# Moving the skip projection of a four-layer graph network from the node stage into the edge passes

## The chip, the cores and the metric

The kernel runs on one core of a Trainium2 chip. The metric is device time in microseconds (us) of one execution; lower is better. Engines are named as in the profile: PE (TensorE matmuls), PEld (its weight loads), DVE (VectorE), ACT (ScalarE), POOL (GpSimd), SP (the queue that issues most transfers).

## The reference, cut to what matters

Four graph layers run over 3125 nodes of 256 features and 53125 edges sorted by destination. Layers 0 to 2 are not touched. The fourth one is two graph attentions in a row, each of this form:

```python
def _transformer_conv(x, src, dst, edge_attr, Wq, bq, Wk, bk, Wv, bv, We, be, Ws, bs):
    q = (x @ Wq + bq).reshape(n, H, C)          # H = 4 heads, C = 64
    k = (x @ Wk + bk).reshape(n, H, C)
    v = (x @ Wv + bv).reshape(n, H, C)
    e = (edge_attr @ We + be).reshape(-1, H, C)
    alpha = einsum('ehc,ehc->eh', q[dst], k[src] + e) / sqrt(C)
    ...
    out = segment_sum((v[src] + e) * softmax_over_dst(alpha)[..., None], dst)
    return out.reshape(n, H * C) + x @ Ws + bs
h = relu(_transformer_conv(x, ..., Wq1, ..., bs1))
out = _transformer_conv(h, ..., Wq2, ..., bs2)
x = _layernorm(x + out)
```

The term `x @ Ws + bs` is the skip row of a node; the change is about where it is computed.

## The kernel before, in words

Nodes are held as 25 tiles of 128 rows (`NT`), in 5 groups of 5 (`NG`, `GRP`). Edges are held as 440 tiles of 128 edges (`ET`), taken as 220 pairs; 4 pairs are a chunk (`NH` = 55 chunks), 8 pairs a softmax batch. The program is a list of phases with a barrier after each. Five matter here:

- `finish2` ends layer 2 and runs `Projection(scope, 1, X, None)`. PE turns each node tile (`turn`, L1504, two 128x128 transposes), ACT copies it to `xT` (`take_turned`, L1523), and PE multiplies it by the four weights q, k, v, s side by side in `wq`: for each tile four matmuls of 512 columns (`products`, L1515), into two banks, with three tiles of banks in rotation. DVE takes the banks (`take`): q into `H` (L1540), k and v into `kv` (L1541, L1544), the skip rows into `skip` (L1546). SP stores `kv` to `kv_tab` and `skip` to `skip_tab`. POOL zeroes `acc`, a group at a time.
- `attend(1)` is the pass over the edges. A step p works on several pairs at once. PE makes the edge terms of pair p + 6, ahead of time (`edge_terms`, L1926), the queries of pair p + 1 (`queries`, L1937), and adds pair p - 12 into its nodes (`scatter`, L1955). DVE multiplies by the queries (L1783), reduces (L1789), runs a softmax batch during four of eight steps, and adds the products to `acc` (`add_window`, L1831). ACT fills the edge terms into the ring `t_kv` (L1876, L1877), makes one-hot matrices (L1886, L1888) and weighs two of the four heads (L1909). POOL gathers the rows of `kv_tab` into the same ring, with an add.
- Two pairs in eight, those with p % 8 equal to 4 or 6, are `plain`: their edge terms are not made six steps ahead but one step ahead. So the last edge terms of chunk 2k + 1 (pairs 8k + 4 to 8k + 7) are those of pair 8k + 6, at step 8k + 5, and the first ones of chunk 2k + 3 are those of pair 8k + 13, at step 8k + 7.
- SP loads for each chunk the turned edge attributes `aT` (512 KB, L1750) and the destination places `lo_b` (256 KB, L1753). Both have three buffers. The load of `aT` for chunk g waits until the edge terms of chunk g - 3 are all made. All these loads stand in one queue in program order.
- `between` makes relu of the first attention, projects it with the second weights, and adds `x` and the bias in `xr_b` to its skip rows (`Projection(scope, 2, H, xr)`); `attend(2)` is the second pass and `last_rows` the end.

The order on every engine is the order in which the code is written; no scheduler moves anything. An engine executes its own instructions in that order, so one that waits holds up all behind it. The functions that the change touches:

Of the kernel before, what the change touches and what calls it, by code (L numbers as in the profile page):

```python
# [60 lines left out]
def graph_layers(nc, a, out):  # L61
    ctx = ExitStack()
    with ctx:
# [37 lines left out]
        attrT_tab = dram("attrT_tab", [ED, EA * P])  # L101
        attr = a["edge_attr_128"]
# [1358 lines left out]
        class Projection:  # L1461


            def __init__(self, scope, layer, rows, onto):
                ln = str(layer)
                self.layer, self.rows, self.onto = ln, rows, onto
# [3 lines left out]
                self.wq = held(scope, f"wq{ln}", [P, 2, 1024])  # L1470
                self.b_all = held(scope, f"b_all{ln}", [P, 1024])
                self.b_e = held(scope, f"b_e{ln}", [P, F])
                self.xT = held(scope, f"xT3{ln}", [P, 4, 2, P])
                self.kv = held(scope, f"kv{ln}", [P, 2, GRP, KVW])
                self.skip = held(scope, f"skip{ln}", [P, 2, GRP, F])

            def load(self, sp):
                for n, letter in enumerate("qkvs"):
                    sp.dma_start(self.wq[:, :, n * F:(n + 1) * F], a[f"L3_gnn_W{letter}{self.layer}"].rearrange("(k p) f -> p k f", p=P)).then_inc(self.ld_w, 16)
                    sp.dma_start(self.b_all[:, n * F:(n + 1) * F], a[f"L3_gnn_b{letter}{self.layer}"].unsqueeze(0).broadcast_to([P, F])).then_inc(self.ld_w, 16)  # L1480
# [3 lines left out]
            def store_tiles(self, sp, i, tab):  # L1484
                for t in range(i * GRP, (i + 1) * GRP):
                    sp.wait_ge(self.mm_taken, 2 * (t + 1))
                    sp.dma_start(kv_tab[t * P:(t + 1) * P, :], self.kv[:, i % 2, t % GRP, :]).then_inc(self.out_done[i % 2], 16)
                    sp.dma_start(tab[t * P:(t + 1) * P, :], self.skip[:, i % 2, t % GRP, :]).then_inc(self.out_done[i % 2], 16)

            def store(self, sp, i, tab):  # L1490
                sp.wait_ge(self.mm_taken, (i + 1) * GRP * 2)
                sp.dma_start(table_rows(kv_tab, i), self.kv[:, i % 2, :, :]).then_inc(self.out_done[i % 2], 16)
                sp.dma_start(table_rows(tab, i), self.skip[:, i % 2, :, :]).then_inc(self.out_done[i % 2], 16)

            def stored(self, sp):
                for u in range(2):
                    groups = (NG + 1 - u) // 2
                    sp.wait_ge(self.out_done[u], (groups + (GRP - 1) * (u == (NG - 1) % 2)) * 32)
# [8 lines left out]
            def products(self, pe, t):  # L1507
                if t == 0:
                    pe.wait_ge(self.ld_w, 160)
# [9 lines left out]
            def take_turned(self, act, t):  # L1519
                act.wait_ge(self.xt_ready, t + 1)  # L1520
                if t >= 4:
                    act.wait_ge(self.mm_ready, 2 * (t - 3))
                nc.scalar.copy(self.xT[:, t % 4, :, :], PS[6 + t % 2][:, 0:2 * P].rearrange("p (k c) -> p k c", k=2)).then_inc(self.xt_taken, 1)  # L1523

            def begin(self, dve, step):
                b_all = self.b_all
                dve.wait_ge(self.ld_w, 160)
# [5 lines left out]
            def take(self, dve, t):  # L1533
                i, n = t // GRP, t % GRP
                b_all = self.b_all
                if n == 0 and i >= 2:
                    dve.wait_ge(self.out_done[i % 2], i // 2 * 32)
# [6 lines left out]
                nc.vector.tensor_tensor(by_head(self.kv[:, i % 2, n, F:KVW])[:, :, 0:C3], by_head(vs[:, 0:F]), by_head(b_all[:, 2 * F:3 * F]), ALU.add)  # L1544
                more = b_all[:, 3 * F:4 * F] if self.onto is None else self.onto[:, i % 2, n, :]
                nc.vector.tensor_tensor(self.skip[:, i % 2, n, :], vs[:, F:512], more, ALU.add).then_inc(self.mm_taken, 1)  # L1546
# [7 lines left out]
        def finish2():  # L1554
            h_ready, n_ready, t_ask, t_ready, var_ready, std_ready, f_ready, x_ready, x_out, dv, ac = [
                sem("f2_" + n) for n in "h_ready n_ready t_ask t_ready var_ready std_ready f_ready x_ready x_out dve act".split()]
            with ExitStack() as scope:
# [3 lines left out]
                pr = Projection(scope, 1, X, None)  # L1561
                acc_zero = sem("f2_acc_zero")
                with nc.Block() as block:
                    @block.gpsimd
                    def _(pool):
                        for i in range(NG):
                            pool.wait_ge(h_ready, i + 1)
                            nc.gpsimd.memset(group(acc, i), 0.0).then_inc(acc_zero, 1)
# [113 lines left out]
                    def _(sp):  # L1682
                        pr.load(sp)
                        for i in range(NG):
                            sp.wait_ge(x_ready, i + 1)
                            sp.dma_start(table_rows(x_tab, i), group(X, i)).then_inc(x_out, 16)
                            if i >= 1:
                                pr.store(sp, i - 1, skip_tab)
                        pr.store_tiles(sp, NG - 1, skip_tab)
# [24 lines left out]
        def attend(layer):  # L1714
            tag = f"t{layer}"
            names = "lo_in0 lo_in1 lo_in2 at_in0 at_in1 at_in2 oht_ready oh_ready e_ready filled q_ready q_used sums_done msg_ready act_ready products added zeroed k_added v_added dve act".split()
            (lo_in0, lo_in1, lo_in2, at_in0, at_in1, at_in2, oht_ready, oh_ready, e_ready, filled, q_ready, q_used, sums_done, msg_ready, act_ready,
             products, added, zeroed, k_added, v_added, dv, ac) = [sem(f"{tag}_{n}") for n in names]
            lo_in, at_in = (lo_in0, lo_in1, lo_in2), (at_in0, at_in1, at_in2)
            edge_pairs, place = edge_order()  # L1720
            with ExitStack() as scope:
# [3 lines left out]
                aT = held(scope, f"{tag}_aT", [ED, 3, HB * P])  # L1725
                oh = held(scope, f"{tag}_oh", [P, 2, HB, P])
                ohT = held(scope, f"{tag}_ohT", [P, 2, HB * P])
                lo_b = held(scope, f"{tag}_lob", [P, 3, HB * P], BF16)
                sm = RunningSoftmax(scope, f"{tag}s", H3, None)
                with nc.Block() as block:  # L1730
# [15 lines left out]
                    def _(sp):  # L1746
                        for g in range(NH):
                            if g >= 3:
                                sp.wait_ge(e_ready, max(place[p] for p in range(4 * (g - 3), 4 * (g - 2))) + 1)
                            sp.dma_start(aT[:, g % 3, :], attrT_tab[:, g * HB * P:(g + 1) * HB * P]).then_inc(at_in[g % 3], 16)  # L1750
                            if g >= 3:
                                sp.wait_ge(oht_ready, g - 2)
                            sp.dma_start(lo_b[:, g % 3, :], lo_tab[g * HB * P:(g + 1) * HB * P].unsqueeze(0).broadcast_to([P, HB * P])).then_inc(lo_in[g % 3], 16)  # L1753
# [399 lines left out]
```

## Time and profile before

| what | value |
|---|---|
| median of 3 runs | 4012.09 us (4008.14 to 4012.2) |
| the profiled execution, its own time | 4010.13 us |
| its span in the profile | 4008.3 us |
| mean granted clock of PE over the span | 0.842 of full speed |
| busy share of the span: PE, DVE, POOL, ACT | 76%, 71%, 63%, 50% |
| node stages with a projection (`finish2`, `between`) | 132 us and 112 us |
| edge passes of the fourth layer (`attend(1)`, `attend(2)`) | 834 us and 838 us |

Busy shares are means over stages that differ, so each stage is read by itself. "Idle before" in a row is the time for which the engine had nothing to run before that instruction, and the name behind it is the instruction that ended that. A matmul of 32-bit data stands in the trace as two records, each with a weight load of its own. Rows of a timeline can overlap a little, since an instruction's duration counts its way through the engine; the distance from one start to the next is what it costs in a full queue.

### The profile page before, as it was taken

To read this page: it belongs to the slowest core of one execution; us is meant where nothing else is said; L and a number is where in the kernel's file an instruction comes from. 1 tells how busy PE (TensorE), PEld (TensorE's weight loads), DVE (VectorE), ACT (ScalarE), POOL (GpSimd) and SP (SyncE) were. 2 spreads that over 40 slices of the span, in tenths; PEclk is the share of its full clock that TensorE was granted. 3 is DMA by queue.
4 is the path that set the end of the run, shared out by engine and by line. 5 is a ranking of instruction groups with operands and counts; after the bars stand their busy time and mean duration, and the time that the engine had idled before them with its cause. 6 is when DMAs were issued, how large, how long until landed. Compare 5 with 4: busy or idle time off the path is not lost. (4 is left out here: it accounts for less than half of the span.)

```text
span 4008.3 us, 53382 instructions
## 1 busy us (share of the span) xinstructions
PE 3052.3 (76%) x11623; PEld 2127.5 (53%) x11623; DVE 2832.1 (71%) x7343; ACT 1996.9 (50%) x5861; POOL 2545.2 (63%) x2236
## 2 busy tenths in 40 slices
PE   5676763777778837878858788888888688888883
PEld 4444542444444525555534666666753466666662
DVE  4556556555553637777764899999986599999996
ACT  3444553111111423333342678787871378787885
POOL 4777772777772047777701888878840688777870
PEclk7777775999998956666669899999989899999996
DMA  4655444777775135444515999999954899999992
GB/s 142 137 131 131 133 127 108 235 230 228 232 230 127 57 101 133 132 133 132 115 41 168 200 216 200 213 194 213 198 111 151 198 205 208 198 206 202 208 195 77
DMA packets 368822, 661.09 MB, mean 165 GB/s; under 512 B 62674, under 2 KB 165059, under 8 KB 368516
## 3 DMA queue, kind: packets, MB, share of 16 engines
q0 software_dynamic: 176384, 406.78, 48.9%
q1 hardware_dynamic: 188020, 247.08, 19.6%
q10 hardware_dynamic: 4112, 3.83, 0.3%
q8 instruction: 110, 1.80, 0.2%
q14 instruction: 196, 1.61, 0.1%
HBM read 582.15 MB, written 75.33 MB: 164 GB/s over the span
## 5 line engine op out<-in xcount | busy, mean ns | idle before, releaser
L1743 POOL DMA_INDIRECT t_kv<-kv_tab,srcT x664 | 1033.5, 1557 | 364.0 <-ACT t_kv L1877 183.0
L1328 POOL DMA_INDIRECT grow<-h_tab,srcT x440 | 418.8, 952 | 198.4 <-issue 102.3
L1955 PE MATMUL bank<-t_kv,t_oh 128*128 128x260 f32 x1760 | 491.5, 404 | 66.6 <-ACT t_oh L1888 62.0
L484 POOL DMA_INDIRECT grow<-h_tab,srcT x440 | 420.2, 955 | 164.3 <-issue 96.6
L783 POOL DMA_INDIRECT grow<-x_tab,srcT x440 | 416.4, 946 | 153.5 <-issue 96.6
L1926 PE MATMUL bank<-we,t_aT 128*128 128x256 f32 x1760 | 498.3, 420 | 19.1 <-DMA t_aT<-attrT_tab 17.4
L1937 PE MATMUL bank<-H,t_ohT 128*128 x1760 | 481.0, 398 | 19.2 <-DVE t_ks L1783 19.2
L1909 ACT ACTIVATE t_kv<-t_kv 128x64 f32<-128x64 f32 x1760 | 461.6, 333 | 0.4 <-DVE t_kv L1799 0.4
L918 PE MATMUL bank<-grow,oh 128*128 128x272 f32 x880 | 299.4, 449 | 136.7 <-DMA grow<-x_tab,srcT 85.6
L1831 DVE TENSOR_TENSOR acc<-acc,bank 128x260 f32 x880 | 361.6, 411 | 57.9 <-PE bank L1955 53.0
L1955 PEld LDWEIGHTS bank<-t_kv,t_oh 128*128 128x128 f32 x1760 | 317.4, 195 | 156.2 <-ACT t_oh L1888 81.3
L1457 PE MATMUL bank<-grow,oh 128*128 128x257 f32 x880 | 372.7, 575 | 34.4 <-ACT grow L1426 34.4
L1937 PEld LDWEIGHTS bank<-H,t_ohT 128*128 128x128 f32 x1760 | 348.6, 201 | 75.0 <-issue 23.5
L1926 PEld LDWEIGHTS bank<-we,t_aT 128*128 128x128 f32 x1760 | 347.7, 205 | 76.1 <-DMA t_aT<-attrT_tab 19.1
L831 DVE TENSOR_TENSOR acc<-acc,bank 128x272 f32 x440 | 192.1, 437 | 271.3 <-PE bank L918 237.0
L634 PE MATMUL bank<-grow,oh 128*128 128x258 f32 x880 | 330.1, 541 | 45.5 <-DVE acc L556 37.1
L1783 DVE TENSOR_TENSOR t_ks<-t_kv,bank 128x512 f32<-128x512 f32 x440 | 298.5, 678 | 71.9 <-DMA t_kv<-kv_tab,srcT 49.3
L866 ACT COPY aT<-bank 128x512 f32<-128x512 f32 x110 | 64.4, 585 | 484.1 <-PE bank L891 481.4
L1886 ACT ACTIVATE t_oh<-iota_n,dlocT 128x128 f32<-128x128 f32 x880 | 303.5, 394 | 0.0
L634 PEld LDWEIGHTS bank<-grow,oh 128*128 128x128 f32 x880 | 229.5, 276 | 123.9 <-ACT grow L609 67.7
L1457 PEld LDWEIGHTS bank<-grow,oh 128*128 128x128 f32 x880 | 228.7, 284 | 93.7 <-ACT grow L1426 51.9
L918 PEld LDWEIGHTS bank<-grow,oh 128*128 128x128 f32 x880 | 152.6, 204 | 235.8 <-DMA grow<-x_tab,srcT 158.6
(401 smaller groups left out, 5263.4 us busy)
## 6 DMA issues: line engine op xcount, KB each, us to landing
t_aT<-attrT_tab SPq DMA_DIRECT2D x110, 512.0 KB, 8.1
lob<-lo_tab SPq DMA_DIRECT2D x110, 256.0 KB, 3.6
arow<-in_edge_attr SPq DMA_DIRECT2D x440, 64.0 KB
attrT_tab<-aT SPq DMA_DIRECT2D x55, 512.0 KB, 3.5
t_lob<-lo_tab SPq DMA_DIRECT2D x110, 256.0 KB, 9.3
grow<-h_tab,srcT POOLq DMA_INDIRECT x880, 2.8
t_kv<-kv_tab,srcT POOLq DMA_INDIRECT x880, 6.3
kv_tab<-kv SPq DMA_DIRECT2D x8, 1290.0 KB, 5.2
```

The lines of the kernel that those rows point to most:

```text
L484: nc.gpsimd.indirect_dma_start(out=grow[:, t % RA, :], out_offset=None, in_=h_tab, in_offset=bass.IndirectOffsetOnAxis(ap=srcT[:, t:t + 1] ...
L634: nc.tensor.matmul(PS[t % WIN][:, 0:F + 2], oh[:, g % 2, u, :], grow[:, t % RA, :], start=True, stop=True).then_inc(products, 1)
L783: nc.gpsimd.indirect_dma_start(out=grow[:, t % RA, 0:F], out_offset=None, in_=x_tab, in_offset=bass.IndirectOffsetOnAxis(ap=srcT[:, t:t + ...
L918: nc.tensor.matmul(PS[t % WIN1][:, 0:AC], oh[:, g % 2, u, :], grow[:, t % RA, :], start=True, stop=True).then_inc(products, 1)
L1328: nc.gpsimd.indirect_dma_start(out=grow[:, t % R2, :], out_offset=None, in_=h2_tab, in_offset=bass.IndirectOffsetOnAxis(ap=srcT[:, t:t + 1 ...
L1457: nc.tensor.matmul(PS[2 + t % WIN2][:, 0:F + 1], oh[:, t // HB % 2, t % HB, :], grow[:, t % R2, 0:F + 1], start=True, stop=True).then_inc( ...
L1743: nc.gpsimd.indirect_dma_start(out=kv[:, u, :], out_offset=None, in_=kv_tab, in_offset=row, compute_op=ALU.add).then_inc(g_ready[u], 16)
L1831: nc.vector.tensor_tensor(window, window, PS[4 + t % WIN3][:, 0:LHW], ALU.add).then_inc(added, 1)
L1909: last = nc.scalar.activation(part, part, ACT.Copy, scale=u_rows[:, t % UB, h, C3:C3 + 1])
L1926: mm = nc.tensor.matmul(PS[j % 2][:, v * F:(v + 1) * F], aT[:, g % 3, u * P:(u + 1) * P], we[:, :], start=True, stop=True)
L1937: mm = nc.tensor.matmul(PS[2 + p % 2][:, v * F:(v + 1) * F], ohT[:, g % 2, u * P:(u + 1) * P], H[:, ds(blocks[u], 1), :].rearrange("p b f ...
L1955: nc.tensor.matmul(PS[4 + t % WIN3][:, 0:LHW], oh[:, t // HB % 2, t % HB, :], kv[:, t % UB, F:KVW], start=True, stop=True).then_inc(produc ...
```

## The change

The skip rows leave both projections and are computed inside the edge passes.

- `Projection` multiplies only by q, k and v: 512 + 256 columns for each tile instead of 512 + 512. DVE no longer takes skip rows, SP no longer stores them. The turned tiles `xT` are kept: POOL stores each, 128 KB, to the new table `xt_tab` (`store_turned`), between its memsets of `acc`, and ACT waits with a buffer of `xT` until its store has landed.
- In a pass, at every pair q with q % 8 equal to 6, PE makes the skip rows of one node tile, half of the columns with each of the pair's two edge tiles: two matmuls of 128 columns into free columns 260 to 387 of the bank that the scatter's products use. In `add_window` DVE adds those columns to the tile `base`, ahead of its own addition.
- SP loads the turned tile (`xs`) and what it is added to (`base`: the bias in pass 1, in pass 2 the rows of `skip2_tab`, which `between` now stores), and stores the finished tile: three transfers of 128 KB for every second chunk.
- To make room, the rings of `aT` and `lo_b` have two buffers instead of three. The load for chunk g now waits for the edge terms of chunk g - 2.

```diff
         class Projection:
...
-                self.wq = held(scope, f"wq{ln}", [P, 2, 1024])
+                self.wq = held(scope, f"wq{ln}", [P, 2, 768])
...
+            def store_turned(self, pool, t):
+                pool.wait_ge(self.xt_taken, t + 1)
+                nc.gpsimd.dma_start(xt_tab[t, :, :], self.xT[:, t % 4, :, :].rearrange("p k c -> p (k c)")).then_inc(self.xt_out[t % 4], 16)
...
             def products(self, pe, t):
...
+                    n = (512, F)[half]
                     for k in range(2):
-                        mm = nc.tensor.matmul(PS[2 * (t % 3) + half][:, :], self.xT[:, t % 4, k, :], self.wq[:, k, half * 512:(half + 1) * 512],
+                        mm = nc.tensor.matmul(PS[2 * (t % 3) + half][:, 0:n], self.xT[:, t % 4, k, :], self.wq[:, k, half * 512:half * 512 + n],
...
                 if t >= 4:
                     act.wait_ge(self.mm_ready, 2 * (t - 3))
+                    act.wait_ge(self.xt_out[t % 4], t // 4 * 16)
...
-                more = b_all[:, 3 * F:4 * F] if self.onto is None else self.onto[:, i % 2, n, :]
-                nc.vector.tensor_tensor(self.skip[:, i % 2, n, :], vs[:, F:512], more, ALU.add).then_inc(self.mm_taken, 1)
...
         def attend(layer):
...
+            def node_tile(q):
+
+                return q // 8 if q % 8 == 6 and q // 8 < NT else None
...
-                aT = held(scope, f"{tag}_aT", [ED, 3, HB * P])
+                aT = held(scope, f"{tag}_aT", [ED, 2, HB * P])
...
-                lo_b = held(scope, f"{tag}_lob", [P, 3, HB * P], BF16)
+                lo_b = held(scope, f"{tag}_lob", [P, 2, HB * P], BF16)
+                wskip = held(scope, f"{tag}_ws", [P, 2, F])
+                xs = held(scope, f"{tag}_xs", [P, 2, 2, P])
+                base = held(scope, f"{tag}_base", [P, 2, F])
...
                         for g in range(NH):
-                            if g >= 3:
-                                sp.wait_ge(e_ready, max(place[p] for p in range(4 * (g - 3), 4 * (g - 2))) + 1)
-                            sp.dma_start(aT[:, g % 3, :], attrT_tab[:, g * HB * P:(g + 1) * HB * P]).then_inc(at_in[g % 3], 16)
...
+                            if g >= 2:
+                                sp.wait_ge(e_ready, max(place[p] for p in range(4 * (g - 2), 4 * (g - 1))) + 1)
+                            sp.dma_start(aT[:, g % 2, :], attrT_tab[:, g * HB * P:(g + 1) * HB * P]).then_inc(at_in[g % 2], 16)
...
+                            if g % 2 == 0 and 0 <= (g - 8) // 2 < NT:
+                                store_node_tile((g - 8) // 2)
+                            if g % 2 == 0 and 0 <= (g - 4) // 2 < NT:
+                                load_node_tile((g - 4) // 2)
...
                         def add_window(t, block_of):
                             dve.wait_ge(products, t + 1)
+                            n, half = node_tile(t // 2), slice(t % 2 * P, (t % 2 + 1) * P)
+                            if n is not None:
+                                dve.wait_ge(base_in[n % 2], (n // 2 + 1) * 16)
+                                nc.vector.tensor_tensor(base[:, n % 2, half], base[:, n % 2, half], PS[4 + t % WIN3][:, LHW:LHW + P], ALU.add).then_inc(skipped, 1)
...
                                 if t >= WIN3:
                                     pe.wait_ge(added, t - WIN3 + 1)
+                                n, half = node_tile(q), slice(t % 2 * P, (t % 2 + 1) * P)
+                                if n is not None:
+                                    pe.wait_ge(ws_in, 16)
+                                    pe.wait_ge(xs_in[n % 2], (n // 2 + 1) * 16)
+                                    for k in range(2):
+                                        nc.tensor.matmul(PS[4 + t % WIN3][:, LHW:LHW + P], xs[:, n % 2, k, :], wskip[:, k, half], start=(k == 0), stop=(k == 1))
                                 nc.tensor.matmul(PS[4 + t % WIN3][:, 0:LHW], oh[:, t // HB % 2, t % HB, :],
```

On SP, in the steady part of pass 1, two chunks (2k + 3 and 2k + 4) now bring seven transfers where they brought four; `t_aT` and `t_lob` are the chunk's two loads, `t_xs`, `t_base` and `skip_tab` those of a node tile. The change:

```order
L1787 DMA t_aT<-attrT_tab 128x1024
L1790 DMA t_lob<-lo_tab 128x1024
L1787 DMA t_aT<-attrT_tab 128x1024
L1790 DMA t_lob<-lo_tab 128x1024
L1782 DMA skip_tab<-t_base 128x256
L1776 DMA t_xs<-xt_tab 128x256
L1778 DMA t_base<-in_L_gnn_bs 128x256
```

The three new transfers stand behind the four loads that are released together; the first `t_aT` of the four is now the one whose buffer PE has just left and will ask for next. Before, the same place held only the four loads, of the chunks one further on.

On PE, at step 8k + 2 and the start of step 8k + 3 of pass 1 (the scatter of a pair with q % 8 equal to 6, then the last part of the softmax batch, then the edge terms of two pairs). Before:

```order
L1937 MATMUL bank<-H,t_ohT 128x256
L1955 MATMUL bank<-t_kv,t_oh 128x260 x2
L1245 MATMUL bank<-ones 128x4
L1246 MATMUL bank<-t1s_fac,t1s_first 128x4
L1247 MATMUL bank<-ident,t1s_d 128x64
L1926 MATMUL bank<-we,t_aT 128x256 x4
```

The change:

```order
L1988 MATMUL bank<-H,t_ohT 128x256
L2011 MATMUL bank<-t_ws,t_xs 128x128 x2
L2012 MATMUL bank<-t_kv,t_oh 128x260
L2011 MATMUL bank<-t_ws,t_xs 128x128 x2
L2012 MATMUL bank<-t_kv,t_oh 128x260
L1246 MATMUL bank<-ones 128x4
L1247 MATMUL bank<-t1s_fac,t1s_first 128x4
L1248 MATMUL bank<-ident,t1s_d 128x64
L1977 MATMUL bank<-we,t_aT 128x256 x4
```

Two matmuls of 128 columns stand ahead of each of the two scatter products, and all that follows on PE stands behind them.

## Rows read from the trace of the kernel before

**Rows 1.** Windows by stage: `finish2`, pass 1, `between`, pass 2; columns as named.

```profile
core 0: us, PE busy (x) PEld busy (x) DVE busy (x) ACT busy (x) POOL busy (x), PEclk, DMA share, GB/s
2046.00:2178.00 132.00, 94.05 (x250) 43.26 (x250) 80.46 (x277) 48.66 (x126) 6.24 (x5) 0.85 0.33 114
2178.00:3012.00 834.00, 706.81 (x2920) 538.68 (x2920) 730.38 (x1857) 633.94 (x1929) 627.42 (x440) 0.93 0.93 192
3012.00:3124.00 112.00, 94.27 (x250) 43.17 (x250) 66.67 (x155) 9.32 (x25) 6.16 (x5) 0.92 0.49 164
3124.00:3962.00 838.00, 705.99 (x2920) 539.41 (x2920) 730.71 (x1857) 632.49 (x1928) 626.59 (x440) 0.93 0.93 191
```

**Rows 2.** Waits of DVE in the steady part of pass 1 (2300 to 2950).

```profile
DVE acc L1831 <- PE bank L1955: 16.1, 17, 0.9
DVE t_kv L1771 <- PE bank L1926: 12.4, 8, 1.8
```

**Rows 3.** Timeline of PE, pass 1, step 8k + 5 to the next batch.

```profile
2529.20 1.89 PE L1926 MATMUL bank<-we,t_aT 128*128 128x256 f32 x8
...
2534.45 1.03 PE L1926 MATMUL bank<-we,t_aT 128*128 128x256 f32 x4
2535.32 1.03 PE L1937 MATMUL bank<-H,t_ohT 128*128 x4
...
2537.47 0.30 PE L1229 MATMUL bank<-ident,t1s_al 128*64 128x128 f32 x1 [0.25 <-DVE t_kv L1809]
```

**Rows 4.** Timeline of SP: one burst of loads, the same stretch.

```profile
2531.12 0.33 SPq L1750 DMA_DIRECT2D t_aT<-attrT_tab  x1
...
2532.03 0.44 SPq L1750 DMA_DIRECT2D t_aT<-attrT_tab  x1
```

**Rows 5.** Timelines, last full burst of pass 1: SP, then PE.

```profile
2900.59 0.33 SPq L1750 DMA_DIRECT2D t_aT<-attrT_tab  x1
...
2903.92 1.03 PE L1926 MATMUL bank<-we,t_aT 128*128 128x256 f32 x4
```

**Rows 6.** Landing of `aT`: all 110; two that lead a burst (2616.4, 3223.8); a store alike.

```profile
DMA to landing us min/median/max: 5.3/8.1/11.0
...
DMA to landing us min/median/max: 5.3/5.3/5.3
...
DMA to landing us min/median/max: 7.9/7.9/7.9
...
attrT_tab<-aT SPq DMA_DIRECT2D x55, 512.0 KB, 3.5
```

**Rows 7.** Timeline of DVE behind that burst, step 8k + 8.

```profile
2537.33 0.68 DVE L1783 TENSOR_TENSOR t_ks<-t_kv,bank 128x512 f32<-128x512 f32 x1
2537.93 0.41 DVE L1263 TENSOR_TENSOR_SCAN t1s_run<-pen,bank 64x128 f32<-64x128 bf16 x1
```

**Rows 8.** Timelines, steps 8k + 2 and 8k + 3: PE, then DVE.

```profile
2519.54 1.14 PE L1955 MATMUL bank<-t_kv,t_oh 128*128 128x260 f32 x4 [1.36 <-ACT t_oh L1888]
...
2520.36 0.42 DVE L1831 TENSOR_TENSOR acc<-acc,bank 128x260 f32 x1 [0.94 <-PE bank L1955]
...
2521.30 0.41 DVE L1831 TENSOR_TENSOR acc<-acc,bank 128x260 f32 x1
2521.63 0.15 DVE L1796 COPY t1s_fm<-bank 128x4 f32<-128x4 f32 x1
```

**Rows 9.** Timeline of PE in `between`: one node tile.

```profile
3066.28 3.60 PE L1515 MATMUL bank<-wq,xT 128*128 128x512 f32 x8
3069.71 0.38 PE L1504 MATMUL bank<-ident,H 128*128 128x128 f32 x2
```

**Rows 10.** Window of 1 us after PE's idle time; starts of two batches.

```profile
2522.00:2523.00 1.00, 1.00 (x4) 0.82 (x3) 0.96 (x2) 0.96 (x4) 0.70 (x2) 0.50 0.82 107
...
2507.98 0.30 PE L1229 MATMUL bank<-ident,t1s_al 128*64 128x128 f32 x1 [0.25 <-DVE t_kv L1809]
...
2565.41 0.30 PE L1229 MATMUL bank<-ident,t1s_al 128*64 128x128 f32 x1 [0.25 <-DVE t_kv L1809]
```

More of the change, by code:

```diff
@@ L1461, in graph_layers, with __init__ @@
         class Projection:
-            def __init__(self, scope, layer, rows, onto):
+            def __init__(self, scope, layer, rows):
                 ln = str(layer)
-                self.layer, self.rows, self.onto = ln, rows, onto
+                self.layer, self.rows = ln, rows
                 names = "ld_w xt_ready xt_taken mm_ready mm_taken".split()
@@ L1497, in stored, with zero_and_store, zero @@
                     groups = (NG + 1 - u) // 2
-                    sp.wait_ge(self.out_done[u], (groups + (GRP - 1) * (u == (NG - 1) % 2)) * 32)
+                    sp.wait_ge(self.out_done[u], (groups + (GRP - 1) * (u == (NG - 1) % 2)) * 16)
+            def store_turned(self, pool, t):
+                pool.wait_ge(self.xt_taken, t + 1)
+                nc.gpsimd.dma_start(xt_tab[t, :, :], self.xT[:, t % 4, :, :].rearrange("p k c -> p (k c)")).then_inc(self.xt_out[t % 4], 16)
+            def zero_and_store(self, pool, h_ready, acc_zero):
+                def zero(i):
+                    pool.wait_ge(h_ready, i + 1)
+                    nc.gpsimd.memset(group(acc, i), 0.0).then_inc(acc_zero, 1)
+                zero(0)
+                for t in range(NT):
+                    self.store_turned(pool, t)
+                    if t % GRP == 1 and t // GRP + 1 < NG:
+                        zero(t // GRP + 1)
+                for u in range(4):
+                    pool.wait_ge(self.xt_out[u], (NT + 3 - u) // 4 * 16)
             def turn(self, pe, t):
@@ L1565, in _ @@
                     def _(pool):
-                        for i in range(NG):
-                            pool.wait_ge(h_ready, i + 1)
-                            nc.gpsimd.memset(group(acc, i), 0.0).then_inc(acc_zero, 1)
+                        pr.zero_and_store(pool, h_ready, acc_zero)
                     @block.vector
@@ L1755, in _ @@
+                        for n in range((NH - 8 + 1) // 2, NT):
+                            store_node_tile(n)
+                        for u in range(2):
+                            sp.wait_ge(skip_out[u], (NT + 1 - u) // 2 * 16)
                     @block.vector
@@ L1990, in between @@
             ld_x = [sem(f"b_ld_x{u}") for u in range(2)]
-            h_ready, dv = [sem("b_" + n) for n in "h_ready dve".split()]
+            xr_out = [sem(f"b_xr_out{u}") for u in range(2)]
+            h_ready, xr_ready, dv = [sem("b_" + n) for n in "h_ready xr_ready dve".split()]
             with ExitStack() as scope:
@@ L2001, in _ @@
                     def _(pool):
-                        for i in range(NG):
-                            pool.wait_ge(h_ready, i + 1)
-                            nc.gpsimd.memset(group(acc, i), 0.0).then_inc(acc_zero, 1)
+                        pr.zero_and_store(pool, h_ready, acc_zero)
                     @block.sync
@@ L2017, in _ @@
                         for i in range(NG):
+                            sp.wait_ge(xr_ready, i + 1)
+                            sp.dma_start(table_rows(skip2_tab, i), xr[:, i % 2, :, :]).then_inc(xr_out[i % 2], 16)
                             if i + 1 < NG:
-                                pr.store(sp, i, skip2_tab)
+                                pr.store(sp, i)
                             else:
-                                pr.store_tiles(sp, i, skip2_tab)
+                                pr.store_tiles(sp, i)
                             if i + 2 < NG:
+                                sp.wait_ge(xr_out[i % 2], (i // 2 + 1) * 16)
                                 rows_of_x(i + 2)
                         pr.stored(sp)
+                        for u in range(2):
+                            sp.wait_ge(xr_out[u], (NG + 1 - u) // 2 * 16)
                     @block.vector
```

65 lines of the change are left out of this document (40 added, 25 removed).

## The prediction

> **What bounds the kernel now.** I read the windows by stage first. The two edge passes take 834 and 838 us, the two projection stages 132 and 112 us [rows 1]. In a pass no engine is idle for long: PE is busy 707 us of 834, DVE 730, POOL 627. The reader should see a balanced loop, in which a delay has little room to hide. The DMA share of 0.93 there is not a full memory path: the bytes come to 192 GB/s only, and the steady part has no wait of DVE for a gather. DVE waits there for PE alone, in 17 of the 22 or so batches 0.94 us for a scatter product, and in 8 of them up to 1.8 us for edge terms [rows 2]. So the pass is set by DVE together with PE: DVE's own work, and what it waits for PE between. In `between` PE is busy 94 us of 112; its eight records of 512 columns for a tile take 3.43 us and the next tile follows at once [rows 9]. That stage is PE's, and so is most of `finish2` from its first product on.
>
> **The change part by part.**
>
> *Columns taken out of the projections.* Eight records take 3.43 us, 0.429 each [rows 9]. Four of them become half as wide, so a tile saves 4 x 0.214 = 0.86 us; 25 tiles save 21.5 us for each layer, 43 for both, as long as PE stays the bound. DVE also loses an addition of 256 columns for each tile, which only keeps it behind PE. What can be late next is DVE in a group of five tiles: it must still make the next group's rows between two tiles, and PE now reaches them sooner (some 2.8 us for a tile, not 3.65). For `finish2` I take 20 us, for `between` 18, together **-38 us**. Bounds: 43 if nothing else binds, 20 if one of the two stages gives nothing.
>
> *Turned tiles kept.* POOL issues 25 stores of 128 KB in each stage, between its five memsets; it is busy 6 us of each stage [rows 1], so it has the time. SP loses the skip stores and, in `between`, gets stores of `xr_b` of the same size. ACT waits for the store of four tiles before, 11 us at the new pace. A store of 512 KB lands in 3.5 us [rows 6], and these are a quarter of it. A group's memset stands ahead of one of them, which can hold ACT by a microsecond or two; this is why I gave `between` less. Cost nothing beyond that; if the cover is gone, up to 20 us.
>
> *Skip products in the passes.* At step 8k + 2 PE gets four matmuls of 128 columns, eight records. By columns they cost half of a record of 256 columns; such a record costs 0.216 us (eight take 1.73 from 2529.20 to the queries behind them, [rows 3]), so 0.11 each and 0.86 us together. The place is a bad one. PE comes there from a wait of 1.36 us for ACT, DVE stands waiting 0.94 us for the product [rows 8], and the new matmuls are written behind those same waits, so they can't run inside them. DVE gets its first product 0.43 us later, then has two additions of 128 columns. From additions of 260 columns at 0.33 us start to start [rows 8] and of 512 at 0.60 [rows 7] one of 128 costs 0.20. That makes 0.43 + 0.40 = 0.83 us on DVE; PE is 0.86 late for the weights and the edge terms behind. I take 0.95 us with a little for weight loads, 25 times in each pass: **+48 us**. Bounds: 0.4 us each, DVE's additions alone, 20 us; and 2.1 us each, if a narrow record costs as much as one of 256 columns, 105 us.
>
> *The ring of aT: two buffers for three.* This is the largest term. Before, a burst of loads leaves at 2531.12, just when PE has made the last edge terms of chunk 2k + 1, and holds chunks 2k + 4 and 2k + 5 [rows 4]. Chunk 2k + 3 has long been there. Now chunk 2k + 3 needs the buffer of chunk 2k + 1, so its load leaves at this moment, and PE asks for it at 2534.45, in step 8k + 7 [rows 3]: 3.33 us later. At the last full burst of the pass it is 3.33 again [rows 5], and so at nearly all 54 bursts, since PE runs the same eight matmuls between. A load that leads a burst lands after 5.3 to 7.9 us [rows 6]; of 16 whose landing the trace has, all lie in that range, with a mean of 6.5. So PE stands still for 6.5 - 3.3 = 3.1 us (2.0 to 4.6). Behind it are queued the queries of pair 8k + 8, the scatter, and the turning of the batch's scores at 2537.47, which had 0.25 us of slack. DVE runs the scan on those at 2537.93 [rows 7], 0.16 us after PE's row ends at 2537.77; so 0.4 us of the stall is absorbed, and 2.7 reach DVE, which then starts the softmax chain of the batch late. I see nothing later that gives it back: through that chain PE, ACT and DVE wait for each other in turn. It happens for chunks 3, 5, ... 53, 26 in each pass: 52 x 2.7 = **+140 us**. Bounds: 52 x (5.3 - 3.73) = 82 and 52 x (7.9 - 3.73) = 217. A gain is excluded, since a load is never earlier than before. The even chunks are safe: theirs goes out 0.9 us later [rows 4] and lands after at most 11.0 [rows 6], but is asked for only five steps after its release; at 28 us for eight steps that is some 17 us.
>
> For the size of one such load the Trainium skill (DMA: Bandwidth & Descriptors, section Bandwidth) lists 0.95 us for 64 KB and 6.15 us for 1 MB; my estimate between them for 512 KB is 3.4 us. By it the ring would cost nothing and the sum would be 4020. The trace disagrees: in this loop, beside the gathers, no load of this size landed in under 5.3 us.
>
> *Transfers of the node tiles.* Three of 128 KB for each batch of 28 us are 0.4 MB, 14 GB/s on top of 192 [rows 1]. They stand on SP behind the four loads. SP waits there for the store to land before the next tile's load, and nothing is due from SP for two dozen microseconds. Nothing.
>
> **The sum.** Against the profiled execution's own time of 4010.1 (2 us under the median of the runs): 4010.1 - 38 + 48 + 140 = **4160 us**.
>
> **The rivals.**
>
> *Half clock behind each new stall.* PE already runs at 0.50 of its clock, its lower level, for some 2.5 us in some batches, right after its two idle stretches in the softmax chain [rows 10]. A batch with it takes 29.5 us (2507.98 to 2537.47), one without 27.9 (to 2565.41, [rows 10]): 1.6 us. If the new stall brings one to the two batches in three that now have none, that is 35 x 1.6 = 55 more: 4215. For it: more idle time in one place. Against it: idle stretches of nearly 2 us now often pass unpunished. 22%. The Trainium skill (TensorE: Matmul & The Clock Gate, section on HAM oscillation) describes this, a wait for a transfer in each tile that sends the engine back to half rate each time.
>
> *A shorter stall.* With DVE waiting, the loop is less crowded and the lead load lands near its minimum: 82 for the ring, and 25 to 48 for the products: about 4090. 12%.
>
> *The projections give little back.* Turned stores hold ACT, or DVE's group work holds PE: 4180 to 4200. 5%.
>
> *Faster after all.* The one mechanism is that the load is in time. A store of the same 512 KB lands in 3.5 us [rows 6]; if the load leading the burst did so too, under 3.33 + 0.41 = 3.74 us, the ring would cost nothing; and if the skip products cost DVE's additions alone, 4010 - 43 + 20 = 3987. It decides at a landing of 3.74 us. 16 landings of 5.3 and more speak against it. 5%, and 3% for something between that ends within 0.2%.
>
> **How the numbers follow.** The forecast has 53%. 0.2% (8 us, about what a measurement here can tell from no change) bounds "same": faster 5%, same 3%, slower 92%. The range leaves out the faster case and the far ends of the unknown costs: from the shorter stall, 4085, to the half clock with a somewhat larger stall, 4240.
>
> **What would show it.** PE's edge terms would have a wait for `t_aT` of 2 to 4.6 us, 26 times in each pass, always in odd chunks, some 3.3 us after the issue. DVE's scan (L1263 before) would wait for PE's turned scores. DVE's wait for scatter products would grow from 0.94 to about 1.4 us in one place of each batch. A batch would take 31 to 32 us and a pass some 930, and each projection stage would be about 20 us shorter. The prediction is wrong if the edge terms' wait is absent or under 1 us, if other work is drawn into the stall, or if passes grow by less than 50 us each.

## The result and the profile after

| | before | changed |
|---|---|---|
| median | 4009.78 us (4004.43 to 4016.55, 8 runs) | 4239.79 us (4229.98 to 4246.75, 8 runs) |
| ratio | 1 | 1.0571, 95% interval 1.0557 to 1.0585 |
| the profiled execution: own time, span | 4010.13, 4008.3 us | 4233.79, 4232.0 us |
| mean granted clock over the span | 0.842 | 0.836 |

The change makes the kernel 230 us slower. The forecast was 4160, its range 4085 to 4240. The median lies 0.2 us inside the upper end of that range, and single runs lie on both sides of it.

The windows by stage come first, as in [rows 1]: `finish2`, pass 1, `between`, pass 2 of the changed kernel. Each stage runs here from DVE's first row, or from SP's first load, to that of the next.

```profile
core 0: us, PE busy (x) PEld busy (x) DVE busy (x) ACT busy (x) POOL busy (x), PEclk, DMA share, GB/s
2049.20:2165.70 116.50, 73.63 (x250) 43.33 (x250) 72.12 (x254) 48.22 (x126) 19.73 (x30) 0.84 0.36 127
2165.70:3133.70 968.00, 764.09 (x3120) 584.57 (x3120) 746.41 (x1907) 638.82 (x1929) 627.28 (x440) 0.90 0.85 176
3133.70:3227.00 93.30, 74.49 (x250) 43.84 (x250) 58.14 (x129) 9.30 (x25) 19.42 (x30) 0.91 0.70 229
3227.00:4186.70 959.70, 749.91 (x3120) 573.31 (x3120) 746.59 (x1907) 637.43 (x1929) 629.22 (x440) 0.92 0.86 178
```

The two node stages became shorter, the two passes much longer. With the same bounds the stages before are these:

```profile
2045.60:2178.90 133.30, 94.05 (x250) 43.26 (x250) 80.89 (x280) 48.66 (x126) 6.24 (x5) 0.85 0.32 113
2178.90:3013.40 834.50, 706.81 (x2920) 538.68 (x2920) 730.36 (x1858) 633.94 (x1929) 627.42 (x440) 0.93 0.93 192
3013.40:3125.20 111.80, 94.27 (x250) 43.17 (x250) 66.60 (x154) 9.32 (x25) 6.16 (x5) 0.93 0.49 164
3125.20:3963.00 837.80, 705.99 (x2920) 539.41 (x2920) 730.73 (x1858) 632.54 (x1929) 626.59 (x440) 0.93 0.93 191
```

So 16.8 and 18.5 us were gained in the node stages, and 133.5 and 121.9 lost in the passes: 220 together. In a pass DVE is busy only 16 us longer than before. The rest is waiting. PE shows more busy time too, 57 us in pass 1, more than its 200 new records of a node tile's products can be; its mean clock there fell from 0.93 to 0.90.

Who waits: PE over both passes, first before and then changed; then DVE in pass 1 of the changed kernel, 2300 to 3020 (engine and line, what it waited for, us in total, times, longest).

```profile
PE bank L1926 <- DMA t_aT<-attrT_tab: 17.4, 2, 8.8
```

```profile
PE bank L1977 <- DMA t_aT<-attrT_tab: 189.1, 54, 7.9
```

```profile
DVE t_ks L1830 <- PE bank L1988: 84.6, 31, 5.7
DVE t_base L1876 <- PE bank L2012: 28.1, 23, 2.1
DVE t1s_run L1264 <- PE bank L1230: 11.5, 21, 1.3
```

Before, PE waited for the edge attributes only at the start of each pass. These two waits are still there (7.9 and 7.3 us); the other 52, 26 in each pass, are new, and have a mean of 3.3 us (173.9 us in all). DVE, which waited for edge terms and scatter products before [rows 2], now waits mostly for the queries behind that stall. One burst and what follows, on SP, then PE (timelines, as [rows 3, 4]):

```profile
2636.98 0.33 SPq L1787 DMA_DIRECT2D t_aT<-attrT_tab  x1
```

```profile
2639.39 1.09 PE L2012 MATMUL bank<-t_kv,t_oh 128*128 128x260 f32 x4
2643.38 1.71 PE L1977 MATMUL bank<-we,t_aT 128*128 128x256 f32 x4 [2.90 <-DMA t_aT<-attrT_tab]
2644.88 1.91 PE L1988 MATMUL bank<-H,t_ohT 128*128 x4
2646.58 1.35 PE L2012 MATMUL bank<-t_kv,t_oh 128*128 128x260 f32 x4
2647.77 0.27 PE L1230 MATMUL bank<-ident,t1s_al 128*64 128x128 f32 x1
```

The load leaves at 2636.98, PE would go on at 2640.3, and goes on at 2643.38, 6.4 us after the issue. But see what comes then: the queries' four records take 1.70 us from start to start, where they took 0.86 [rows 3]. Windows of 1 us show why (the third number from the end is the granted clock):

```profile
2641.00:2642.00 1.00, 0.00 (x0) 0.00 (x0) 1.00 (x3) 0.80 (x4) 1.00 (x1) 1.00 0.82 193
2645.00:2646.00 1.00, 1.00 (x4) 0.82 (x3) 0.00 (x0) 0.88 (x2) 0.00 (x0) 0.50 1.11 282
2648.00:2649.00 1.00, 1.00 (x7) 0.55 (x5) 0.92 (x3) 0.97 (x5) 0.70 (x2) 1.00 1.11 237
2659.00:2660.00 1.00, 0.58 (x3) 0.57 (x3) 0.69 (x1) 1.00 (x5) 0.00 (x0) 0.50 0.61 107
```

PE stood idle at full clock, then came back at 0.50 just when DVE waits for it: in that window DVE has no work. This does not follow every stall. Here is one of 3.74 us, longer than the one above:

```profile
2744.61 1.13 PE L1977 MATMUL bank<-we,t_aT 128*128 128x256 f32 x4 [3.74 <-DMA t_aT<-attrT_tab]
2747.32 0.27 PE L1230 MATMUL bank<-ident,t1s_al 128*64 128x128 f32 x1
```

The scores are turned 2.7 us after the edge terms, at full pace, where it took 4.4 us above (2643.38 to 2647.77). In the batch that began at 2647.77 the clock also falls later, after PE's idle time in the softmax chain, to 0.50. There the skip products run, on PE and then DVE (to compare with [rows 8]):

```profile
2659.46 1.20 PE L2011 MATMUL bank<-t_ws,t_xs 128*128 128x128 f32 x4 [0.42 <-issue]
2660.45 0.81 PE L2012 MATMUL bank<-t_kv,t_oh 128*128 128x260 f32 x2
2661.10 0.61 PE L2011 MATMUL bank<-t_ws,t_xs 128*128 128x128 f32 x4
2661.54 0.60 PE L2012 MATMUL bank<-t_kv,t_oh 128*128 128x260 f32 x2
```

```profile
2661.30 0.29 DVE L1876 TENSOR_TENSOR t_base<-t_base,bank 128x128 f32<-128x128 f32 x1 [1.53 <-PE bank L2012]
2661.51 0.42 DVE L1882 TENSOR_TENSOR acc<-acc,bank 128x260 f32 x1
```

Two matmuls cost 0.44 us at full clock (2661.10 to 2661.54), 0.99 at half (2659.46 to 2660.45). DVE's addition costs 0.21. In the node stages PE's tile has the length it should have, 2.80 us against 3.65:

```profile
3184.18 0.38 PE L1522 MATMUL bank<-ident,H 128*128 128x128 f32 x2
3184.40 2.75 PE L1534 MATMUL bank<-wq,xT 128*128 128x512 f32 x8
3186.98 0.38 PE L1522 MATMUL bank<-ident,H 128*128 128x128 f32 x2
```

### The profile page after: what moved, and what is told of

The parts are those of the page before. It is cut to its first block and busy times, and to the rows that moved or that the text cites. A ratio compares the mean times of both kernels' runs of the same rounds, so it can differ in the third digit from the quotient of the medians.

```text
span 4232.0 us, 54528 instructions
## 1 busy us (share of the span) xinstructions
PE 3116.9 (74%) x12023; PEld 2207.2 (52%) x12023; DVE 2849.9 (67%) x7393; ACT 2006.3 (47%) x5861; POOL 2574.0 (61%) x2286
## 5 line engine op out<-in xcount | busy, mean ns | idle before, releaser
L1769 POOL DMA_INDIRECT t_kv<-kv_tab,srcT x664 | 1044.2, 1573 | 520.6 <-ACT t_kv L1928 374.7
L2012 PE MATMUL bank<-t_kv,t_oh 128*128 128x260 f32 x1760 | 516.7, 415 | 19.7 <-ACT t_oh L1939 15.0
L1988 PE MATMUL bank<-H,t_ohT 128*128 x1760 | 511.9, 419 | 13.8 <-DVE t_ks L1830 13.5
L1977 PEld LDWEIGHTS bank<-we,t_aT 128*128 128x128 f32 x1760 | 335.0, 200 | 261.7 <-DMA t_aT<-attrT_tab 211.1
L1988 PEld LDWEIGHTS bank<-H,t_ohT 128*128 128x128 f32 x1760 | 364.2, 211 | 82.7 <-issue 21.5
L1927 ACT COPY t_kv<-bank 128x512 f32<-128x512 f32 x332 | 191.9, 578 | 406.3 <-PE bank L1977 406.3
L2012 PEld LDWEIGHTS bank<-t_kv,t_oh 128*128 128x128 f32 x1760 | 334.7, 206 | 92.7 <-ACT t_oh L1939 21.4
L635 PEld LDWEIGHTS bank<-grow,oh 128*128 128x128 f32 x880 | 223.2, 269 | 126.3 <-ACT grow L610 74.1
L1458 PEld LDWEIGHTS bank<-grow,oh 128*128 128x128 f32 x880 | 228.2, 283 | 93.9 <-ACT grow L1427 51.1
```

The costliest lines, as they stand in the source:

```text
L635: nc.tensor.matmul(PS[t % WIN][:, 0:F + 2], oh[:, g % 2, u, :], grow[:, t % RA, :], start=True, stop=True).then_inc(products, 1)
L1458: nc.tensor.matmul(PS[2 + t % WIN2][:, 0:F + 1], oh[:, t // HB % 2, t % HB, :], grow[:, t % R2, 0:F + 1], start=True, stop=True).then_inc( ...
L1769: nc.gpsimd.indirect_dma_start(out=kv[:, u, :], out_offset=None, in_=kv_tab, in_offset=row, compute_op=ALU.add).then_inc(g_ready[u], 16)
L1977: mm = nc.tensor.matmul(PS[j % 2][:, v * F:(v + 1) * F], aT[:, g % 2, u * P:(u + 1) * P], we[:, :], start=True, stop=True)
L1988: mm = nc.tensor.matmul(PS[2 + p % 2][:, v * F:(v + 1) * F], ohT[:, g % 2, u * P:(u + 1) * P], H[:, ds(blocks[u], 1), :].rearrange("p b f ...
L2012: nc.tensor.matmul(PS[4 + t % WIN3][:, 0:LHW], oh[:, t // HB % 2, t % HB, :], kv[:, t % UB, F:KVW], start=True, stop=True).then_inc(produc ...
```

## The experiments

Three theories stood after the result. **Ring**: two buffers for `aT` cost nearly all, partly as a stall, partly as half clock behind it. **Products**: the skip products, at a bad place and often at half clock, cost the excess over the forecast. **Clock**: the excess is the half clock after the new stall. Ratios are to the kernel before, on the same chip.

### The ring alone

The kernel before, with the ring of `aT` cut to two and nothing else:

```diff
-                aT = held(scope, f"{tag}_aT", [ED, 3, HB * P])
+                aT = held(scope, f"{tag}_aT", [ED, 2, HB * P])
...
-                            if g >= 3:
-                                sp.wait_ge(e_ready, max(place[p] for p in range(4 * (g - 3), 4 * (g - 2))) + 1)
+                            if g >= 2:
+                                sp.wait_ge(e_ready, max(place[p] for p in range(4 * (g - 2), 4 * (g - 1))) + 1)
```

> The kernel before with one edit: two buffers for aT instead of three. If the ring is the cause of most of the growth, this alone costs 54 stalls of about 3.5 us and the half clock behind them: 4010 + 140 to 220, so 4150 to 4230, with a wait for t_aT at the edge terms in every odd chunk. If instead the skip products at their place on PE are the main cost, the ring alone costs under 80: below 4090.

Measured: 4239.51 us, ratio 1.0577 (1.0560 to 1.0595). This one edit costs 235 us by the medians and 231 by the ratio, as much as the whole change, and 10 more than the upper end of what was expected. The waits of PE show the same stalls:

```profile
PE bank L1926 <- DMA t_aT<-attrT_tab: 194.6, 54, 9.0
```

Without the two waits at the starts of the passes (9.0 and 7.9) these are 52 of 3.4 us.

### The change without the ring's cut

The changed kernel with three buffers for `aT`; the two rows of `rows_i` that the passes don't read moved to the memory that is free by then, to make room.

```diff
-        rows_i = sb("rows_i", [1, 3, EA], I32)
+        rows_2 = sb("rows_2", [1, EA], I32)
...
+        rows_01 = held(first_layers, "rows_01", [1, 2, EA], I32)
...
-                aT = held(scope, f"{tag}_aT", [ED, 2, HB * P])
+                aT = held(scope, f"{tag}_aT", [ED, 3, HB * P])
```

> The changed kernel with three buffers for aT again (the place for it comes from two rows of small integers that the passes don't need). Ring theory: no wait for t_aT, and 4010 - 36 (measured in the two projection stages) + 48 to 60 for the skip products: 4020 to 4035. Products theory: still over 4120.

Measured: 4008.26 us, ratio 1.0009 (0.9993 to 1.0026), 12 us under what was expected, since the products cost less (next run). The stalls are gone; PE waits for `t_aT` only at the start of each pass. All else that the change does, the two buffers for the places and the node tiles' transfers included, costs and gives the same within the noise. With the first experiment this makes a square: the ring costs 231 to 235 us without the rest and 225 (by the ratios) to 231 (by the medians) with it, the rest nothing that can be measured with either ring. The terms add up within the noise, and the products theory falls.

### Without the skip products

The version with three buffers, less the skip products and DVE's additions of them. It leaves the skip rows out of the result.

```diff
                                 n, half = node_tile(q), slice(t % 2 * P, (t % 2 + 1) * P)
                                 if n is not None:
...
-                                        nc.tensor.matmul(PS[4 + t % WIN3][:, LHW:LHW + P], xs[:, n % 2, k, :], wskip[:, k, half], start=(k == 0), stop=(k == 1))
...
-                                nc.vector.tensor_tensor(base[:, n % 2, half], base[:, n % 2, half], PS[4 + t % WIN3][:, LHW:LHW + P], ALU.add).then_inc(skipped, 1)
+                                dve.sem_inc(skipped, 1)
```

> As the changed kernel with three buffers for aT, but without the skip products on PE and without DVE's additions of them in the passes; all transfers stay. It leaves the skip rows out of the result (bias and x only). The difference to the kernel with three buffers is the price of the products: 48 by my sum (0.95 us for each of 50 node tiles), 20 if only DVE's additions count, 80 or more if they also bring the half clock. Its own time: 4010 - 36 = 3974 if the node tiles' transfers cost nothing.

Measured: 3972.04 us, ratio 0.9914 (0.9897 to 0.9930), 2 us from what was expected. So the node stages' gain less what the transfers cost is 33 us, of 35 in the stages by the profile. The products cost 36 us by the medians and 38 by the ratios, give or take some 9: about 0.7 for each of 50 tiles, against 0.95 in the forecast.

### The stall filled with work

The changed kernel, with PE busy while it waits. Nothing is left out; the edge terms overwrite what it writes to the bank.

```diff
-                            if j == min(place[n] for n in range(4 * g, 4 * g + 4)):
-                                pe.wait_ge(at_in[g % 2], (g // 2 + 1) * 16)
...
+                            if j == min(place[n] for n in range(4 * g, 4 * g + 4)):
+                                if g % 2 == 1 and g >= 3:
+                                    for _ in range(7):
+                                        nc.tensor.matmul(PS[j % 2][:, 0:F], ident[:, :], H[:, 0, :], start=True, stop=True)
+                                pe.wait_ge(at_in[g % 2], (g // 2 + 1) * 16)
```

> The changed kernel, but ahead of each wait for an odd chunk PE runs seven matmuls of 256 columns (3.0 us) whose result is overwritten. It computes the same. If the half clock behind the stall costs what I did not count, PE's granted clock stays at 1.0 there and 50 to 80 us come back: 4160 to 4190. If the clock does not matter, or the stall is all, the time stays at 4240 within 10, or grows a little where the matmuls are longer than the stall.

Measured: 4141.06 us, ratio 1.0339 (1.0317 to 1.0362): 99 us less than the changed kernel by the medians, 93 by the ratios, by doing more. That is 19 us less than the lowest expected. Its timeline of PE at the stall:

```profile
2515.82 1.09 PE L2015 MATMUL bank<-t_kv,t_oh 128*128 128x260 f32 x4
2516.75 3.19 PE L1976 MATMUL bank<-H,ident 128*128 128x256 f32 x14
2519.88 1.13 PE L1980 MATMUL bank<-we,t_aT 128*128 128x256 f32 x4
2520.85 1.07 PE L1991 MATMUL bank<-H,t_ohT 128*128 x4
2521.76 1.04 PE L2015 MATMUL bank<-t_kv,t_oh 128*128 128x260 f32 x4
```

PE is as late as before for its edge terms, 3.1 us behind the last scatter product, but what follows has its full pace again. The window 2300 to 2850 of both, the changed kernel first:

```profile
2300.00:2850.00 550.00, 440.26 (x1838) 340.13 (x1837) 437.43 (x1114) 373.62 (x1133) 369.53 (x261) 0.92 0.89 185
```

```profile
2300.00:2850.00 550.00, 488.24 (x2201) 384.64 (x2200) 463.80 (x1201) 397.39 (x1204) 396.24 (x277) 0.98 0.92 196
```

The mean clock rises from 0.92 to 0.98, and in the same 550 us DVE gets through 1201 instructions instead of 1114. So of the ring's 231 us, 99 are half clock that the filling takes away, and 133 (4141 - 4008) are left, 2.6 us for each of 52. The second number is a lower bound of the bare stall: the version with three buffers has half clock of its own in the softmax chain, and in the filled one it costs less (table below).

### The load cut in two

Two buffers as in the change, but of an odd chunk's load the pairs 1 and 3 go alone, as soon as pairs 1 and 3 of the odd chunk before it are done; the plain pairs 0 and 2 follow, with a semaphore of their own.

```diff
+                                for n, landed in ((1, at_in[1]), (0, at_late)):
+                                    if g >= 2:
+                                        sp.wait_ge(e_ready, max(place[4 * (g - 2) + n], place[4 * (g - 2) + n + 2]) + 1)
+                                    sp.dma_start(by_pair(aT[:, 1, :], n), by_pair(chunk, n)).then_inc(landed, 16)
```

> The changed kernel with its two buffers for aT, but the load of each odd chunk is cut in two: pairs 8k + 5 and 8k + 7 of the chunk behind free their half of the buffer four steps before the last plain pair does. If the cost is only that the load for pair 8k + 13 leaves too late, the stalls are gone and the time is that of three buffers, 4008 within 10. If two buffers cost for another reason (later landings, the places' two buffers), some of the 230 stays: over 4060.

Measured: 4003.08 us, ratio 0.9990 (0.9978 to 1.0002), as expected. Two buffers are enough when what is waited for is freed in the order in which it is asked for. That a smaller load lands sooner is not the reason. The half loads take this long to land:

```profile
DMA to landing us min/median/max: 4.4/6.9/9.0
```

Even the fastest would be late if it left 3.3 us ahead. In the steady part of pass 1 one leaves at 2513.55 and its edge terms start at 2529.62, 16 us later. The cause of the stall is thus the release, not the size of the ring.

### The skip products ahead of the waits

In `scatter`, for both edge tiles of the pair, the skip products are written ahead of the waits for the one-hot matrices and for ACT's weights. They now wait only for the bank and for their own loads. First on the version with the load cut in two:

```diff
+                            n = node_tile(q)
+                            if n is not None:
+                                pe.wait_ge(ws_in, 16)
+                                pe.wait_ge(xs_in[n % 2], (n // 2 + 1) * 16)
+                                for t in range(2 * q, 2 * q + 2):
+                                    half = slice(t % 2 * P, (t % 2 + 1) * P)
+                                    pe.wait_ge(added, t - WIN3 + 1)
+                                    for k in range(2):
+                                        nc.tensor.matmul(PS[4 + t % WIN3][:, LHW:LHW + P], xs[:, n % 2, k, :], wskip[:, k, half], start=(k == 0), stop=(k == 1))
                             for t in range(2 * q, 2 * q + 2):
```

> The same with the skip products written ahead of the scatter's waits for ACT, so that PE makes them in the 1.4 us in which it stands there anyway. Of the 36 us that the products cost, PE's part (0.43 to 0.86 us for each of 50 tiles, 20 to 40) goes and DVE's additions stay: 3980 to 3990 with three buffers' pace, if the place is what they cost; 4008 if the place doesn't matter.

Measured: 3978.11 us, ratio 0.9927 (0.9914 to 0.9941).

Then on the version with three buffers:

> Three buffers for aT and the skip products ahead of the waits: 3980 to 3990 as for the split load; a difference between the two over 8 us would mean that the split load costs something of its own.

Measured: 3979.39 us, ratio 0.9918 (0.9905 to 0.9932). Both agree, and lie 1 or 2 us under what was expected. The early place gives 25 us on the split load, on the same chip, and 29 by the medians (36 by the ratios) on three buffers, where the chips differ. What is left of the products' 36 is between 2 and 11 us. With that the idea of the change beats the kernel before, by 0.7 to 0.8%.

### PE kept busy in the softmax chain

Kernel before and changed kernel both have half clock behind PE's idle time in this chain. To the version with three buffers and early products this adds:

```diff
+                                if batch[1] == 2 and p + AHEAD + 1 < PAIRS:
+                                    j = place[p + AHEAD + 1]
+                                    last = edge_pairs[j - 2]
+                                    pe.wait_ge(*((v_added, plains(last) + 1) if plain(last) else (filled, last + 1 - plains(last))))
+                                    for _ in range(3):
+                                        nc.tensor.matmul(PS[j % 2][:, 0:F], ident[:, :], H[:, 0, :], start=True, stop=True)
                                 sm.pe(pe, batch[0], 2 * batch[1], sums_done, min(PAIRS, 8 * batch[0] + 8))
```

> As the one with three buffers and early products, and ahead of PE's wait for the batch's factors (1.7 to 2.2 us idle, step 8k + 2) three matmuls of 256 columns whose result is overwritten. Clock theory: PE's half clock, 5 to 7 us in 100 of a pass, shrinks and 10 to 30 us come back, to 3955 to 3975. If the half clock of the plain kernel lies where it costs nothing, no change; if the extra matmuls delay the chain, slower by up to 50 x 0.5 us.

Measured: 3960.99 us, ratio 0.9880 (0.9865 to 0.9895), inside what was expected and the fastest version. The window 2300 to 2850 has a mean clock of 1.00:

```profile
2300.00:2850.00 550.00, 510.49 (x2340) 402.86 (x2341) 521.54 (x1351) 443.32 (x1358) 442.06 (x314) 1.00 1.02 222
```

The same six lines in the kernel before:

> The kernel before, untouched but for three matmuls of 256 columns (result overwritten) ahead of PE's wait for the batch's factors. The version with early products gained 18 us by them. If that gain is the clock's and not something of the new code, the kernel before gains 10 to 25 as well: 3983 to 3998. If the gain came from the new code's order, no change or a loss: 4005 to 4030.

Measured: 4000.36 us, ratio 0.9992 (0.9982 to 1.0002). This expectation missed: 4 us, within the noise. In the kernel before the mean clock rises only from 0.97 to 0.98:

```profile
2300.00:2850.00 550.00, 500.81 (x2185) 389.76 (x2183) 511.14 (x1304) 448.23 (x1372) 445.89 (x313) 0.98 0.99 206
```

and PE's timeline there has a second idle time in the chain, which the fastest version has filled with the skip products. First the kernel before with the six lines, then the fastest:

```profile
2514.51 1.46 PE L1968 MATMUL bank<-H,ident 128*128 128x256 f32 x6
2516.37 0.19 PE L1241 MATMUL bank<-ident,t1s_rowC 1*64 1x1 f32 x1 [0.40 <-DVE t1s_fac L1293]
...
2519.84 1.14 PE L1955 MATMUL bank<-t_kv,t_oh 128*128 128x260 f32 x4 [1.36 <-ACT t_oh L1888]
```

```profile
2503.45 0.19 PE L1244 MATMUL bank<-ident,t1s_rowC 1*64 1x1 f32 x1 [0.40 <-DVE t1s_fac L1296]
...
2505.40 1.05 PE L2008 MATMUL bank<-t_ws,t_xs 128*128 128x128 f32 x8
2506.92 1.14 PE L2017 MATMUL bank<-t_kv,t_oh 128*128 128x260 f32 x4 [0.47 <-issue]
```

The wait of 1.36 us is still empty here. Filling it as well was not tried, but the traces show what it is worth. Half clock costs by where in the batch it falls. In the kernel before, the first row here begins a batch in which the clock falls about 8 us behind the turning of the scores; the batch still takes 27.8 us, up to the last row:

```profile
2339.20 0.30 PE L1229 MATMUL bank<-ident,t1s_al 128*64 128x128 f32 x1 [0.18 <-DVE t_kv L1809]
2348.00:2349.00 1.00, 1.00 (x4) 0.82 (x3) 0.97 (x4) 0.26 (x2) 0.69 (x2) 0.50 1.11 200
2367.02 0.30 PE L1229 MATMUL bank<-ident,t1s_al 128*64 128x128 f32 x1 [0.25 <-DVE t_kv L1809]
```

The table has the 44 middle batches of each profiled execution, 22 of each pass, from one turning to the next, sorted by where the granted clock falls to 0.50 in windows of 0.5 us: count, then mean length in us.

| version | no fall | 8 to 10 us in | 13 to 14 us in | at the wait for `aT` |
|---|---|---|---|---|
| before | 17: 27.9 | 11: 28.1 | 16: 29.5 | - |
| before, six records more | 30: 27.9 | 0 | 14: 29.5 | - |
| three buffers, no products | 23: 27.8 | 7: 27.9 | 14: 29.5 | - |
| three buffers | 25: 28.8 | 19: 30.1 | 0 | - |
| three buffers, early products | 28: 28.2 | 16: 29.3 | 0 | - |
| the same, six records more | 44: 28.2 | 0 | 0 | - |
| changed | 8: 31.9 | 2: 32.4 | 0 | 34: 34.2 |
| changed, stall filled | 30: 31.8 | 14: 31.8 | 0 | 0 |

In the kernel before, the six records took away all 11 early falls, worth 0.2 us each, and only 2 of the 16 later ones, worth 1.6 each: 5 us. In the version with early products an early fall costs 1.1 us, and all 16 are gone: 18 us, as measured.

## Why the prediction was right or wrong, point by point

- *Projections.* Forecast -38, measured -35 in the two stages by the profile. `finish2` gave 17 instead of 20, `between` 18.5 against 18. POOL's stores hid: their landing has a median of 2.3 us, and one wait of the whole kernel, 2.8 us, is put down to them.
- *Skip products.* Forecast +48, measured +36, and most of it is the place, as the working had it: written ahead of the waits they cost 2 to 11 us. In batches in which the clock does not fall, the products at their place cost 1.0 us (28.8 against 27.8) and ahead of the waits 0.35, close to the 0.95 and to the 0.40 for DVE's additions in the sum. So the working held for such a batch. The total is smaller by noise and by half clock that falls elsewhere in these versions; how much each makes was not separated.
- *The ring.* The mechanism was right in each part that the trace can show: the chunk, the step, the interval of 3.3 us, 26 stalls in each pass. The stall was sized at 3.1 us and is 3.3. Of it 2.7 were to reach DVE; batches without half clock grow by 3.1 (31.9 against 28.8). That is about 160 us in 52 stalls, and the filled version has 133, against +140. One sign differs: DVE was to wait for the turned scores, and that wait is small (11.5 us in 21 times); it waits earlier, for the queries that stand in the same queue behind the stall (84.6 us in 31). A batch takes 33.7 us instead of 31 to 32, and a pass 960 to 968 instead of some 930.
- *The clock.* This is the step that failed: the sum puts the half clock behind the new stall at nothing, and it costs 93 to 99 us. The forecast had it as a rival beside the sum, at 22% and 55 us. The reason given against it, that idle stretches of nearly 2 us often pass unpunished, compared them with a new one of 3 us and more. Of the 44 stalls in the table 34 are followed by half clock, so the rival's two in three was near; ten are not. The price was too low: the forecast took 1.6 us from the kernel before, while a batch with half clock behind the stall takes 2.4 us longer than one without it (34.2 against 31.9). There the turning comes 1.7 us later, and in 16 of the 34 batches the clock also falls in the softmax chain. The reading of the kernel before was off in one point too: the clock falls in 27 of its 44 middle batches, where the forecast had one in three, and costs 1.6 us in 16 of them. The Trainium skill (TensorE: Matmul & The Clock Gate, section on HAM oscillation) has this pattern, a wait for a transfer in every tile that throws the engine back to half rate each time; the trace agrees for 34 of the 44 stalls, with 0.50 in the windows behind them, and not for the other ten.
- *The load's time.* My estimate of 3.4 us from the Trainium skill's table (DMA: Bandwidth & Descriptors, section Bandwidth), by which the ring would have cost nothing, does not hold beside the gathers: PE got the data 6.4 us after the issue in the burst shown.
- *The sum.* 35 gained, 36 lost, 133 lost and 99 lost make +233; measured +230. That this lies inside the range, by 0.2 us, is luck. The upper end was meant for this rival with a somewhat larger stall, but no sum set it at 4240, and the rival's price in it was too low.

## What to carry to other kernels

Before a ring is made smaller, write down for the slot that is reused when its last reader ends and when the next content is first asked for. Compare that interval with the landing times of loads at that very place in the queue, not with their median. Where readers finish out of order, free and load a slot in the parts that are finished together; here this took the whole cost of the smaller ring away. A stall of PE inside a dense stretch has to be priced twice: for its length, and for half clock behind it, which came here behind three stalls in four. New work for PE belongs ahead of a wait, not behind it.

## What the runs showed of the hardware

- Work whose result is thrown away made the kernel faster: 14 records in each of 52 stalls, 99 us; six in each softmax batch, 18 us.
- Half clock of PE costs by where it falls: in the kernel before 0.2 us for a batch when it falls 8 us behind the turning of the scores, and 1.6 when it falls 13 to 14 us behind it. Six more records in each batch took away the first kind there and gave 4 us, no more than noise; in the version with early products, where the early fall costs 1.1 us, they gave 18.
